# Graph attention with a gated feed-forward: 512 queries by 13 key tiles a pass, transposed value sums, Wv after the sums

### What is the reference?

```python
# x: 3327 x 256, float32; adj: 3327 x 3327 booleans, one in 208 set
h = layernorm(x)
scores = where(adj.T, (h @ Wq.T) @ (h @ Wk.T).T, -1e30)
attn = where(adj.T, softmax(scores, axis=1), 0)
x = x + attn @ (h @ Wv.T)
h = layernorm(x)
probs, idx = top_k(softmax(h @ router_w.T), 2)            # 64 experts, 256 places each
keep = place_in_queue_of_its_expert < 256
ffn = gelu(h @ w1.T + b1) @ w2.T + b2                     # 256 -> 1024 -> 256, one FFN for all experts
x = x + ffn * sum(probs of the kept picks)
```

### Which lines change?

Attention passes now cover 512 queries. A block of 512 queries is done in two halves of 13 key tiles each, so a step is one key tile by 512 queries; the last 256 queries go as before, in steps of two key tiles. The second half continues the running maximum of the first; the sums of the first half are scaled by the exponential of the change of the maximum and kept in SBUF, then those of the second are added. The value product is turned round: the normalised tokens are stationary and the probabilities move, in 512 columns, so that its result is transposed; column 255 of the tokens is replaced by ones. Wv, with its last row subtracted from all rows to make up for the replaced column (the tokens' sum over columns is zero), is applied to the finished, split sums. The mask is added from the edge bytes in one VectorE instruction as (edge - 1) + score, with the scores scaled by 2^-64 and scaled back in the exponential; ScalarE no longer makes masks. GpSimd takes 4 shifts a half instead of 3 a block, and the preparation of the tokens is interleaved with the first steps. Parts of the routing of late tokens move into the feed-forward stage.

```diff
-    POOL_SHIFTS = (4, 7, 10)
+    POOL_SHIFTS = (4, 6, 8, 10)
...
+        def key_tiles(s):
+            b, u = divmod(s, UNITS)
+            return [b % 2 * UNITS + u] if b < WIDE else [2 * u, 2 * u + 1]      # WIDE = 12
...
             def scores(s):
...
+                n = W // len(key_tiles(s))
+                for i, m in enumerate(key_tiles(s)):
+                    keys = slice(m * P, (m + 1) * P)
                     for k in range(KC):
-                        mm = split_product(score_ps[s % 2][:, i * B:(i + 1) * B],
-                                           (xnT_hi[:, k, keys], xnT_lo[:, k, keys]),
-                                           (qT_hi[:, b % 2, k], qT_lo[:, b % 2, k]), k == 0, k == KC - 1)
+                        mm = split_product(score_ps[s % 2][:, i * n:(i + 1) * n], (xnT_hi[:, k, keys], xnT_lo[:, k, keys]),
+                                           (parts[0][:, k], parts[1][:, k]), k == 0, k == KC - 1)
...
             def values(h):
...
-                for t in range(2):
-                    for i in range(2):
-                        hi, lo = pT_hi[:, h % 3, at:at + P], pT_lo[:, h % 3, at:at + P]
-                        pe.matmul(attn_ps[t][:, 0:VW], hi, v_tiles[0][:, m], start=(m == 0), stop=False)
-                        pe.matmul(attn_ps[t][:, 0:D], hi, v_tiles[1][:, m, 0:D], start=False, stop=False)
-                        mm = pe.matmul(attn_ps[t][:, 0:VW], lo, v_tiles[0][:, m], start=False, stop=(m == TILES - 1))
+                for k in range(KC):
+                    if u == 0 and c > 0:
+                        pe.wait_ge(attn_freed, KC * (c - 1) + k + 1)
+                    for i, m in enumerate(tiles):
+                        mm = split_product(attn_ps[k][:, 0:n], (xn_hi[:, m, chans], xn_lo[:, m, chans]),
+                                           (pT_hi[:, h % 3, probs], pT_lo[:, h % 3, probs]), ...)
...
+            def attention(g, t):                                   # Wv, 6 matmuls of 258 or 256 columns
+                for k in range(KC):
+                    pe.matmul(out[:, 0:VW], parts[0][:, k, toks], wv_hi[:, k], start=(k == 0), stop=False)
+                    pe.matmul(out[:, 0:D], parts[0][:, k, toks], wv_lo[:, k], start=False, stop=False)
+                    mm = pe.matmul(out[:, 0:VW], parts[1][:, k, toks], wv_hi[:, k], start=False, stop=(k == KC - 1))
...
             def spread_max(b):
...
-                for t in range(2):
-                    mm = pe.transpose(shift_ps[:, t * P:(t + 1) * P], max_cols[:, t], ident[:])
+                for i in range(4):
+                    mm = pe.transpose(shift_ps[:, i * P:(i + 1) * P], max_cols[:, t:t + 1].to_broadcast([P, P]), ident[:])
...
             def mask(s):
...
-                v.tensor_tensor(slot(s), score_ps[s % 2][:], no_edge[:, s % 2], ALU.add).then_inc(masked, 1)
+                v.scalar_tensor_tensor(out=slot(s), in0=edges_here, scalar=1.0, in1=score_ps[s % 2][:],
+                                       op0=ALU.subtract, op1=ALU.add).then_inc(masked, 1)
...
+            def keep_first(blk):                                   # DVE, at step 3 of every second half
+                for k in range(KC):
+                    v.tensor_tensor(o_sum[:, k], attn_ps[k], block_max[:], ALU.mult).then_inc(attn_freed, 1)
+            def add_second(blk):
+                for k in range(KC):
+                    v.tensor_tensor(o_sum[:, k], attn_ps[k], o_sum[:, k], ALU.add).then_inc(attn_freed, 1)
...
+            def sums_hi(blk):                                      # ACT
+                for k in range(KC):
+                    copy(o_wide[0][:, k], o_sum[:, k]).then_inc(o_hi_out, 1)
...
+            def sums_lo(blk):                                      # POOL
+                for k in range(KC):
+                    g.tensor_tensor(o_wide[1][:, k], o_sum[:, k], o_wide[0][:, k], ALU.subtract).then_inc(o_split, 1)
...
+                boundary = u == 0 and b % 2 == 0 and 0 < b < HALVES    # in TensorE's step
+                if boundary:
+                    values(s - DEPTH)
                 if s < ALL:
                     scores(s)
...
+                if b % 2 == 1 and b < WIDE and u == 10:
+                    queries(b, 0)
+                if b % 2 == 1 and b < WIDE - 1 and u == 12:
+                    queries(b, 1)
```

More of the change, by code:

```diff
@@ L33, in build @@
     B = 2 * P
+    Q = 2 * B
     UNITS = TILES // 2
-    BLOCKS = TILES // 2
-    ALL = BLOCKS * UNITS
-    W = 2 * B
+    HALVES = TILES // 2
+    WIDE = HALVES - 1
+    GROUPS_OF_QUERIES = TILES // 2
+    ALL = HALVES * UNITS
+    W = Q
     VW = D + 2
@@ L43, in build @@
     SHIFT_AT = DEPTH - 2
-    RING = DEPTH + 1
-    POOL_SHIFTS = (4, 7, 10)
+    RING = DEPTH
+    POOL_SHIFTS = (4, 6, 8, 10)
+    CHUNKS = (0, 5, 9, UNITS)
+    CHUNK = 5
+    W1_HI_AT = tuple(WIDE * UNITS + u for u in (9, 11, 12, UNITS + 3))
+    W1_LO_AT = tuple(WIDE * UNITS + u for u in (10, 12, UNITS, UNITS + 4))
     ROUTE = 6
-    assert TILES == 2 * BLOCKS and D == 256 and W == 512 and F % B == 0 and FP == 4
+    assert TILES == 2 * UNITS and WIDE % 2 == 0 and D == 256 and W == 512 and F % B == 0 and FP == 4
     with ExitStack() as ctx:
@@ L279, in wait_probs, with edges_at, parts_of_queries @@
                 engine.wait_ge(probs_split, h + 1 - on_dve)
+        def edges_at(s):
+            b, u = divmod(s, UNITS)
+            part = next(i for i in range(3) if u < CHUNKS[i + 1])
+            at = (part * CHUNK + u - CHUNKS[part]) * W
+            return edges_sb[:, at:at + W], part
+        def parts_of_queries(blk):
+            return 2 * blk + 2 if blk < WIDE // 2 else WIDE + 1
         block = ctx.enter_context(nc.Block())
@@ L328, in load_xhatT @@
                 sp.wait_ge(xhatT_stored, 32 * (b + 1))
-                for half, part in zip(xhatT_out, (qT_hi, qT_lo)):
-                    sp.dma_start(part[:, at].bitcast(F32).rearrange("p k b -> p (k b)"), half[b]).then_inc(xhatT_in[at], 16)
+                for half, part in zip(xhatT_out, q_narrow[at]):
+                    sp.dma_start(part.bitcast(F32).rearrange("p k b -> p (k b)"), half[b]).then_inc(xhatT_in[at], 16)
             def load_w1(p):
-                sp.wait_ge(masks, ALL - UNITS if p == FP - 1 else ALL - 2 * UNITS)
+                if p == 2:
+                    sp.wait_ge(xhat_turned, 10)
+                else:
+                    sp.wait_ge(masked, ALL - UNITS + CHUNKS[min(p, 2) + 1])
@@ L334, in load_w1 @@
                 sp.dma_start(w1nat[p], w1T_in[:, p * B:(p + 1) * B].rearrange("(k p) f -> p k f", p=P)).then_inc(w1_in[p], 16)
[L336 to L346, removed]
-                    load_xhatT(0)
[L348 to L352, removed]
+            for b in range(HALVES):
+                if b == 2:
+                    sp.wait_ge(xn_split, UNITS)
+                    sp.dma_start(wv_nat, WvT.rearrange("(k p) d -> p k d", p=P)).then_inc(wv_in, 16)
+                    sp.dma_start(wv_row, WvT[D - 1:D].broadcast_to([P, D])).then_inc(wv_in, 16)
+                    load_residual(1)
+                if b == 3:
+                    load_residual(0)
+                c = group_in(b)
+                if b < HALVES - 1:
+                    load_edges(b + 1, 0)
+                else:
+                    load_xhatT(0)
+                    load_w1(0)
+                if c is not None and c % 2 == 0:
+                    store_x1(c)
+                    store_x1(c + 1)
+                if b < HALVES - 1:
+                    load_edges(b + 1, 1)
+                if c is not None:
+                    load_residual(c + 2)
+                if b == HALVES - 1:
+                    load_w1(1)
+                    load_w1(2)
+                if c is not None:
+                    store_xhatT(c)
+                if b < HALVES - 1:
+                    load_edges(b + 1, 2)
+                else:
+                    load_w1(3)
@@ L457, in second_norm @@
                 g.tensor_tensor(shift2[:], minus_mean[:], rstd2[:], ALU.mult).then_inc(norm2_ready, 1)
-            for i in range(3):
-                group_norm(i)
-            for u in range(UNITS):
-                first_mask(u)
-                if u % 2 == 0 and 3 + u // 2 < len(GROUPS):
-                    group_norm(3 + u // 2)
+            group_norm(0)
+            group_norm(1)
+            xn_rest(0)
+            group_norm(2)
+            xn_rest(1)
+            xn_rest(2)
             def step(s):
                 b, u = divmod(s, UNITS)
-                if u == 6 and b >= 2:
-                    second_norm(b - 2)
+                if s % 4 == 0 and 3 + s // 4 < len(NORMS):
+                    group_norm(3 + s // 4)
+                if u == 7 and group_in(b) is not None:
+                    second_norm(group_in(b))
                 ahead = s - SHIFT_AT + 1
@@ L537, in queries, with first_queries @@
                                            (xnT_hi[:, k, cols], xnT_lo[:, k, cols]), k == 0, k == KC - 1)
                 mm.then_inc(q_ready, 1)
```

(164 more changed lines are left out.)

667 lines of the change are left out of this document (371 added, 296 removed).

### What did one profiled run look like?

One profiled execution on the slowest core, in us unless ns is written; L12 is line 12 of the kernel. 1 busy time (PEld: TensorE's weight loads), 2 busy tenths in 40 slices (PEclk: granted clock), 3 DMA queues, 4 the chain that ended last, 5 costly groups with the idle time before them and its releaser, 6 DMA issues.

```text
span 720.2 us, 15371 instructions
## 1 busy us (share of the span) xinstructions
PE 701.8 (97%) x5962; PEld 696.8 (97%) x5962; DVE 500.4 (69%) x938; ACT 409.4 (57%) x774; POOL 309.1 (43%) x327
## 2 busy tenths in 40 slices
PE   4999999999999999999999999999999899999998
PEld 3899999999999999999999999999999899999998
DVE  4788667676757888687787867787878655465444
ACT  4653656565565656565565656565565855465453
POOL 5442556455564646455554646554565600000000
PEclk9999999999999999999999999999999999999999
DMA  9101010202020120202020110210225341212111
GB/s 293 62 2 64 1 49 30 78 15 93 16 73 35 31 72 20 78 25 85 16 90 17 40 68 17 77 32 30 89 81 169 118 141 65 89 45 89 48 57 45
DMA packets 28152, 45.81 MB, mean 64 GB/s; under 512 B 3504, under 2 KB 16432, under 8 KB 28080
## 3 DMA queue, kind: packets, MB, share of 16 engines
q1 hardware_dynamic: 27264, 44.25, 18.4%
q10 hardware_dynamic: 816, 0.59, 0.3%
HBM read 31.20 MB, written 13.63 MB: 62 GB/s over the span
## 4 chain that ended last, share of the span: by engine, by line
PE 89%; POOL 4%; DVE 3%; issue 3%; ACT 1%; DMA 1%; SPq 0%; DVEq 0%; POOLq 0%; ACTq 0%
PE score_ps L501 12%; PE score_ps L503 12%; PE score_ps L502 12%; PE attn_ps L579 11%; PE attn_ps L581 10%; PE attn_ps L580 10%; PE attn_ps L501 4%; PE attn_ps L502 4%; PE attn_ps L503 4%; POOL pT_lo L450 1%; DMA ring<-in_x 1%; PE q_ps L503 1%; PE q_ps L502 1%; PE q_ps L501 1%; PE route_ps L598 1%
## 5 line engine op out<-in xcount | busy, mean ns | idle before, releaser
L450 POOL TENSOR_TENSOR pT_lo<-ring,pT_hi 128x512 fp32r<-128x512 f32 x163 | 211.8, 1299 | 226.8 <-ACT ring L806 224.9
L805 ACT ACTIVATE pT_hi<-ring 128x512 fp32r<-128x512 f32 x169 | 106.3, 629 | 203.1 <-DVE ring L1002 121.7
L501 PE MATMUL score_ps<-qT_hi,xnT_hi 128*128 128x256 f32 x780 | 217.9, 279 | 0.0
L502 PE MATMUL score_ps<-qT_lo,xnT_hi 128*128 128x256 f32 x780 | 216.8, 278 | 0.0
L503 PE MATMUL score_ps<-qT_hi,xnT_lo 128*128 128x256 f32 x780 | 216.7, 278 | 0.0
L579 PE MATMUL attn_ps<-v_hi,pT_hi 128*128 128x258 f32 x676 | 195.8, 290 | 3.7 <-POOL pT_lo L450 3.3
L580 PE MATMUL attn_ps<-v_lo,pT_hi 128*128 128x256 f32 x676 | 190.6, 282 | 0.0
L581 PE MATMUL attn_ps<-v_hi,pT_lo 128*128 128x258 f32 x676 | 190.6, 282 | 0.0
L933 DVE TENSOR_TENSOR ring<-score_ps,no_edge 128x512 f32<-128x512 f32 x169 | 116.5, 690 | 104.6 <-PE score_ps L503 94.9
L501 PEld LDWEIGHTS score_ps<-qT_hi,xnT_hi 128*128 128x128 f32 x780 | 147.0, 188 | 0.0
L502 PEld LDWEIGHTS score_ps<-qT_lo,xnT_hi 128*128 128x128 f32 x780 | 146.7, 188 | 0.0
(11 more groups left out here) (154 smaller groups left out, 1068.8 us busy)
## 6 DMA issues: line engine op xcount, KB each, us to landing
edges_sb<-in_edges SPq DMA_DIRECT2D x13, 832.0 KB, 4.5
x<-in_x SPq DMA_DIRECT2D x13, 256.0 KB, 2.7
x_out<-x SPq DMA_DIRECT2D x13, 256.0 KB, 2.0
xhatT_out<-rT_hi SPq DMA_DIRECT2D x13, 256.0 KB, 2.1
xhatT_out<-rT_lo SPq DMA_DIRECT2D x13, 256.0 KB, 2.3
qT_hi<-xhatT_out SPq DMA_DIRECT2D x13, 256.0 KB, 2.7
qT_lo<-xhatT_out SPq DMA_DIRECT2D x13, 256.0 KB, 3.0
ring<-x_out SPq DMA_DIRECT2D x13, 256.0 KB, 2.9
```

Of the source, the lines that this page charges most:

```text
L450: g.tensor_tensor(pT_lo[:, h % 3], slot(h), pT_hi[:, h % 3], ALU.subtract).then_inc(probs_split, 1)
L501: pe.matmul(out_ps, lhs[0], rhs[0], start=start, stop=False)
L502: pe.matmul(out_ps, lhs[0], rhs[1], start=False, stop=False)
L805: a.activation(pT_hi[:, h % 3], slot(h), ACT.Exp).then_inc(exp_hi_out, 1)
```

### How fast was the old version?

| | before |
|---|---|
| time, median of 3 runs | 723.67 us (721.67 to 724.06) |
| time of the profiled execution | 722.03 us |
| span of the profiled execution | 720.2 us |
| TensorE busy, matmuls | 701.8 us (97%), 5962 |
| VectorE busy, instructions | 500.4 us (69%), 938 |
| ScalarE busy, instructions | 409.4 us (57%), 774 |
| GpSimd busy, instructions | 309.1 us (43%), 327 |
| granted TensorE clock | 1.00 of full speed throughout |
| chain that ended last | PE 89%, POOL 4%, DVE 3%, issue 3% |

### What happened to the run time?

Run time went up by 6.5%.

The changed kernel took 770.45 us (770.02 to 771.71) against 723.87 us for the kernel before on the same chip: a ratio of 1.065, 95% interval 1.0621 to 1.0679, so 46.6 us slower. The profiled execution has a span of 769.9 us.

What follows compares the result with a forecast made beforehand. TensorE was taken to bound the attention. From 723.7 us, 24 saved by fewer matmuls, plus 2 for transposes and 5 for handovers, gave 707, rounded down to 705 us, between 696 and 717.

Steps and rivals of the forecast that it cites:

- TensorE bounds the attention, so the step of 24 matmuls counts: Attention: TensorE is busy 97% of the span, waiting only 3.3 us for probabilities; one step takes 2.82 us.
- Halving the number of matmuls saves 22 to 27 us: Attention, 156 of 169 steps: fewer, wider matmuls with the same columns save 0.14 us a step or more; 24 us taken.
- The upper end, 27 us: Attention matmuls: the saving if the turned value product's fixed part also falls to the score's 8 ns.
- Wv on the sums replaces Wv on the tokens at equal cost: Wv's product, moved from the tokens to the finished sums: equal in columns, so no time was added for it.
- The work off TensorE fits; the mask keeps its size: Other engines in the attention: VectorE's mask stays at 0.69 us, ScalarE loses its masks, and the work fits.
- The handovers cost 0 to 1 us each, 5 us in all: New handovers of sums and queries between engines: chains of two to four operations, allowed 5 us in all.
- the cover of two products: At the handovers: two TensorE products of 1.3 us, set against chains of operations of 0.6 to 1.3 us each.
- The strongest way to the other side, 743 us: Attention: fixed cost grows with columns, nothing saved, some 18 handovers stop TensorE 1 us each, plus transposes; slower had chance 0.07.

### Why was the prediction wrong?

The prediction was 705 us, 19 us faster; the kernel took 770.45, 46.6 us slower. The main cause is how the finished value sums are handed on. Per block of 512 queries, VectorE has to take them out of PSUM twice, ScalarE and GpSimd split them, and TensorE multiplies them by Wv. In the changed kernel TensorE stopped for 30.6 us at three points: 20.6 us for GpSimd's split of the sums, 6.8 and 3.2 us for VectorE's two takings. The granted clock fell to about half behind five stops of 3.7 us and one of 2.2 us. Two changes of order alone, GpSimd's split of the sums ahead of the split of that step's probabilities and VectorE's taking of the sums one step earlier, brought 770.45 down to 733.09 us: 37.4 of the 46.6 us.

Point by point:

- **TensorE bounds the attention, so the step of 24 matmuls counts.** Right for the kernel before. It stopped being enough once TensorE waited: between the first and last spread of a maximum over the queries of a block, which bound the middle of the attention, it was idle for 33.5 us, against 1.1 us.
- **Halving the number of matmuls saves 22 to 27 us, since 8 to 13 ns belong to the instruction and not to its columns.** The mechanism holds: with the score products issued in 256 columns again, on top of the two changes of order, the kernel took 743.77 us against 733.09, 10.7 us more or 11.4 ns per added matmul. The size was off. A step of 24 matmuls, now twelve, went from 2.81 to 2.71 us where no small work stood in it, which is 16 us over 156 steps; by the mean distances of the whole traces (116 and 120 ns before, 227 and 229 ns after) it is 13 us. A 512-column score matmul took 227 ns and not 221, because the fixed part of the score matmuls rose from 8 or 9 to 14 ns. (The upper end, 27 us, was also added up 1 us too high: twelve matmuls of 221 ns make 2.65 us, 0.17 us less than 2.82, or 26 us over 156 steps.) In the feed-forward network, whose matmuls kept their shape, the first product went from 114 to 120 ns, nearly 4 us over 624 matmuls. That such a rise can come from the place of the operands in SBUF alone, a pad of 64 unused bytes a partition in the kernel before showed: 736.57 us against 724.26, 12.3 us more, with score matmuls 4 ns and the feed-forward's first product 6 ns dearer. That it is the cause in the changed kernel was not shown: the same pad there, with the sums split and taken earlier, gave 2.2 us more and no faster 512-column matmuls. The Trainium skill, in TensorE: Matmul & The Clock Gate, section "Wait — 56ns, not 53.3ns?", has a fixed cost of about 2.5 ns over N / 2.4 GHz for a warm matmul. By an estimate from that page, 512 columns would take 215.8 ns; here the trace shows 227 to 229 on average, and the measurement decides.
- **Wv on the sums replaces Wv on the tokens at equal cost.** Right in columns: the start became 17.6 us shorter, and 156 matmuls at 119 ns are 18.6 us further on. Other work moved in the start too, and no run separates it.
- **The work off TensorE fits; the mask keeps its size.** Right for the mask (683 ns against 690) and for shares (GpSimd 45%, VectorE 68%). The inference was wrong: a half-idle engine can still be late. GpSimd stood idle for 2.31 us, for most of it with the sums at hand, because its next instruction in order was the split of probabilities that had not come; then it took 1.26 us for those and 2.49 us for the sums.
- **The handovers cost 0 to 1 us each, 5 us in all.** This is the step that failed: the handovers of the sums alone cost 30.6 us of waiting and at least 9.1 us of low clock, 39.7 us in all. I compared the length of each chain with the cover of two products and left out where in the queue of its engine each link stands. And I gave a stop no second price. It has one: behind each of the five stops of 3.7 us TensorE went on at the lower clock level, 1.2 GHz, for some us. With the same wait but TensorE kept busy by matmuls whose result was thrown away, the kernel took 761.38 us: 9.1 us came back, 1.8 us for each of five stops, with nothing delivered earlier. The Trainium skill, in TensorE: Matmul & The Clock Gate, section "What's actually happening", says that a clock gate runs the array at half rate when it has been idle and that activity releases it; the trace agrees at these five places, with a mean granted clock of 0.50 to 0.64 over the 4 us behind each of the five stops, and 1.00 from at most 9 us behind them on.
- **The strongest way to the other side, 743 us: nothing saved by width, and 1 us at each of some 18 handovers.** The handovers were the right place and their price was not: five of them cost 3.7 us and the low clock each. The width saved its 13 to 16 us all the same.

What is left between the kernel with both changes of order, its long stops gone, and the kernel before is 8.6 us by the medians (733.09 against 724.48 us) and 11.0 us between the two profiled executions. In the middle stretch there are 10.4 us more idle time (11.5 against 1.1, in waits of at most 1.7 us: 5.4 us of them for GpSimd's split of the sums, 3.0 us ahead of the spread of the maximum) and 6.3 us more busy time. Of that, 14.3 us are Wv (120 matmuls) and an estimated 2 us transposes, against the 13 to 16 us saved; 3 to 6 us I could not assign. The stretch from the last spread to the end is 12.3 us longer: Wv on the last three groups (36 matmuls, 4.3 us), dearer matmuls in the feed-forward (nearly 4 us), and for the rest routing of late tokens, whose products stand there 12 times instead of 8, a share that no run measured. The start gives back 18.0 us.

### What carries over to other kernels?

When a change makes a new chain across engines, go through the order of instructions on every engine of the chain and put a time on when each link's turn comes; the share of busy time says nothing about it. Put work whose input is ready ahead of work that still waits, and look at what a stop of a bound TensorE costs twice: once as idle time, and again as low clock behind it. Price a wider matmul by the distance between starts in the new layout, not by that in the old one.

### What did the runs show of the hardware?

- Behind all five stops of TensorE of 3.7 us the granted clock fell to about half for some us. Around 2.2 us it went both ways: behind a stop of 2.21 us it was 0.57 over the next window of 4 us, and the same stop was followed by a low clock in the kernel with the sums split first and in the one with the wait filled; behind a stop of 2.16 us it stayed at 1.00. A stop of 2.28 us left it at 1.00 in the profiled execution of the kernel before, and one of 2.29 us at the same place was followed by 0.58 in the kernel before with the pad. In the attention, stops of 0.6 to 1.7 us left it at 1.00. The windows behind the 2.28, the 2.16 and the 2.29 us stop, in this order:

```profile
560.75:564.75 4.00, 4.00 (x33) 4.00 (x34) 2.77 (x5) 3.19 (x7) 4.00 (x3) 1.00 0.37 134
587.90:591.90 4.00, 4.00 (x33) 4.00 (x34) 2.20 (x6) 0.37 (x1) 1.20 (x1) 1.00 0.03 11
571.66:575.66 4.00, 4.00 (x21) 4.00 (x22) 2.03 (x5) 2.66 (x6) 4.00 (x3) 0.58 0.51 137
```

- The fixed part of a float32r matmul is not one number: 8 or 9 ns and 13 ns over its columns were both measured, for score matmuls of 256 columns with the same code. In the kernel before, a pad of 64 bytes ahead of the ring, which moves everything allocated behind it, took score matmuls from one to the other (12.3 us on the whole kernel). In the changed layout the same pad took 512-column score matmuls from 227 to 230 ns.
- Adding a 512-column mask straight from bytes as (byte - 1) + score takes 683 ns on VectorE, no more than an addition of a bf16 mask (690 ns).
